# Expert products of a two-layer gated block: from products with 128 by 128 block-diagonal weights to eight small ones per batch, with the key rows stacked in pairs of batches before the weights are loaded

### What is the reference?

```python
def _L0_ffn_ref(x, switch_w, switch_b, w1, b1, w2, b2, w3, b3):
    B, S, D, E, TOPK, H = (8, 256, 256, 8, 2, 16)
    ...
    logits = x0 @ switch_w.T + switch_b            # one row of 8 logits per batch
    probs = jax.nn.softmax(logits, axis=-1)
    gate, top_idx = jax.lax.top_k(probs, TOPK)     # two experts per batch
    xh = x.reshape(b, s, H, DH).transpose(0, 2, 1, 3)
    ...
    h = jnp.einsum('bhsd,bkfd->bkhsf', xh, w1s) + b1s[:, :, None, None, :]
    h = jax.nn.gelu(h, approximate=False)
    o = jnp.einsum('bkhsf,bkdf->bkhsd', h, w2s) + b2s[:, :, None, None, :]
    o = (o * gate[:, :, None, None, None]).sum(axis=1)
    ...
    out = x + o
    return out @ w3.T + b3
...
x = x + jnp.tanh(g_xattn[0]) * _L0_xattn_ref(_layernorm(x, axis=-1), ctx_2048, mask_Bx1xS2_ff0)
x = x + jnp.tanh(g_ffn[0]) * _L0_ffn_ref(_layernorm(x, axis=-1), ...)
x = x + jnp.tanh(g_xattn[1]) * _L1_xattn_ref(_layernorm(x, axis=-1), ctx_2048, ctx_2048)
x = x + jnp.tanh(g_ffn[1]) * _L1_ffn_ref(_layernorm(x, axis=-1), L1_ffn_Wr, L1_ffn_br, L1_ffn_W1, L1_ffn_W2)
```

### What does the change do?

Pairs of heads get one 32 by 32 or 64 by 32 block of weights. For each batch `up` is eight products of 32 rows by 64 columns (four pairs of heads in each of two halves of the features, both experts side by side), each in its own part of the array, `down` is eight of 64 rows by 32 columns, and one gelu takes all of a batch from four PSUM banks. The bias b3 comes in by a product with a row of ones, and GpSimd's addition of it to x1 is gone. The keys' rests have a buffer of their own (krest), the keys of two batches are stacked by one DMA with runs twice as long, all of this is issued ahead of W1, and W1 and W2 are loaded and split later (W2 in four pieces between the exponentials of the second slot). Key transposes are moved ahead of some transposes of the norm, and VectorE and ScalarE take the query parts of batches 0 and 1 inside the expert loop.

```diff
-        x1b = sbuf("x1b", [P, T, D])
-        x3 = x1b
+        x3 = sbuf("x3", [P, T, D])
+        krest = x3[:].rearrange("p (b t) d -> p b (t d)", b=B)
         x1 = sbuf("x1", [P, T, D])
         x2 = x1
         cx = sbuf("cx", [P, T, D])
-        bd1, bd2 = (cx[:].rearrange("p t d -> p (t d)")[:, n * B * K0 * P:(n + 1) * B * K0 * P].rearrange(
-            "p (n h f) -> p n h f", n=B * K0, h=HC) for n in range(2))
+        up_w = cx[:].rearrange("p t d -> p (t d)")[:, 0:B * K0 * 2 * HD].rearrange("p (b k h f) -> p b k h f", b=B, k=K0, h=2)
+        down_w = cx[:].rearrange("p t d -> p (t d)")[:, B * K0 * 2 * HD:B * (K0 + 1) * 2 * HD].rearrange("p (b h d) -> p b h d", b=B, h=2)
...
+        hidden_heads = [route_t[:, 4 * S * n:4 * S * (n + 1)].rearrange("p (i s) -> p i s", i=4) for n in range(2)]
...
+            sp.wait_ge(ones_b_done, 1)
+            for g in range(2):
+                for n, done in enumerate((kh_done, km_done, kl_done)):
+                    sp.wait_ge(done, 2 * g + 2)
+                    if n == 0:
+                        sp.wait_ge(kT_ps, 2 * g + 2)
+                    for place in KEY_ROWS[n]:
+                        sp.dma_start(kst[HD * place:HD * (place + 1), g].rearrange("d j b c s -> d j (b c s)"),
+                                     kT[:, g, n].rearrange("p b s -> p (b s)")).then_inc(keys_stacked[g], 16)
+            sp.dma_start(kst_flat[KQ:KS].rearrange("r (n s) -> r n s", s=S), ones_b[:].unsqueeze(1).broadcast_to((3, B * H, S))).then_inc(key_ones, 16)
             sp.wait_ge(x1_done, B)
             sp.dma_start(raw_w, W1T.rearrange("p c n -> p (c n)")).then_inc(in_W1, 16)
...
-            sp.wait_ge(W1_high, 1)
-            sp.wait_ge(W1_low, 1)
-            sp.dma_start(raw_w, W2T.rearrange("p m n -> p (m n)")).then_inc(in_W2, 16)
...
+                if s == 0:
+                    sp.wait_ge(W1_high, 1)
+                    sp.wait_ge(W1_low, 1)
+                    sp.dma_start(raw_w, W2T.rearrange("p m n -> p (m n)")).then_inc(in_W2, 16)
...
-            pool.wait_ge(in_b3, 16)
-            link(nc.gpsimd.tensor_scalar(b3_s[:], b3_s[:], tg[:, 2:3], 0.0, ALU.mult, ALU.add))
-            pool.wait_ge(kl_done, B)
-            for b in range(B):
-                pool.wait_ge(x1_done, b + 1)
-                nc.gpsimd.tensor_tensor(tiles(x1b, b), tiles(x1, b), b3_s[:].unsqueeze(1).broadcast_to((P, TB, D)),
-                                        ALU.add).then_inc(x1b_done, 1)
+            for b in range(B):
+                inverse_std(2, b)
...
+            def second_low(n):
+                m = slice(2 * n, 2 * n + 2)
+                pool.wait_ge(W2_high, n + 1)
+                nc.gpsimd.tensor_tensor(W2_l[:, m, :].rearrange("p m n -> p (m n)"), raw_w[:, 2 * D * n:2 * D * (n + 1)],
+                                        W2_h[:, m, :].rearrange("p m n -> p (m n)").bitcast(F32), ALU.subtract).then_inc(W2_low, 1)
...
+            key_high(0)
             qxT_copy(3)
             yT_copy(0)
-            for b in range(1, B):
-                key_high(b - 1)
-                ln_apply(x1, 1, b).then_inc(y_done, 1)
-                yT_copy(b)
-            key_high(B - 1)
+            ln_apply(x1, 1, 1).then_inc(y_done, 1)
+            key_high(1)
+            yT_copy(1)
+            ln_apply(x1, 1, 2).then_inc(y_done, 1)
+            key_high(2)
+            yT_copy(2)
+            ln_apply(x1, 1, 3).then_inc(y_done, 1)
+            key_high(3)
+            yT_copy(3)
...
+            def expert_gelu(b):
+                act.wait_ge(up_ps, b + 1)
+                if b == 0:
+                    act.wait_ge(bias_picked, 1)
+                if b >= 2:
+                    act.wait_ge(down_ps, b - 1)
+                nc.scalar.activation(hidden_heads[b % 2], PS[:, 4:8, 0:S], ACT.Gelu, bias=b1x[:, b:b + 1]).then_inc(up_done, 1)
...
+            expert_gelu(0)
+            expert_gelu(1)
+            expert_gelu(2)
             query_norm(0)
-            expert_gelu(6)
-            expert_gelu(7)
+            expert_gelu(3)
+            query_high(0)
+            query_middle(0)
             query_norm(1)
-            for b in range(B):
-                query_high(b)
-                query_middle(b)
-                if b + 2 < B:
-                    query_norm(b + 2)
-            act.wait_ge(in_W2, 16)
-            nc.scalar.copy(W2_h[:].rearrange("p m n -> p (m n)"), raw_w).then_inc(W2_high, 1)
+            query_high(1)
+            query_middle(1)
+            query_norm(2)
+            query_high(2)
+            query_middle(2)
+            query_norm(3)
+            query_high(3)
+            query_middle(3)
+            act.wait_ge(in_W1, 16)
+            nc.scalar.copy(W1_h[:].rearrange("p c n -> p (c n)"), raw_w).then_inc(W1_high, 1)
+
+            def second_high(n):
+                act.wait_ge(in_W2, 16)
+                nc.scalar.copy(W2_h[:, 2 * n:2 * n + 2, :].rearrange("p m n -> p (m n)"), raw_w[:, 2 * D * n:2 * D * (n + 1)]).then_inc(W2_high, 1)
...
             def key_rest(b):
                 dve.wait_ge(kh_done, b + 1)
-                if b >= 2:
-                    dve.wait_ge(kl_done, b - 1)
-                nc.vector.tensor_tensor(rest[:, b % 2, :], PS[:, key_bank(b), :], kT[:, b, 0, :], ALU.subtract).then_inc(krest_done, 1)
+                nc.vector.tensor_tensor(krest[:, b, :], PS[:, key_bank(b), :], kT[:, b // 2, 0, b % 2, :], ALU.subtract).then_inc(krest_done, 1)
 
             def key_low(b):
                 dve.wait_ge(km_done, b + 1)
-                nc.vector.tensor_tensor(kT[:, b, 2, :], rest[:, b % 2, :], kT[:, b, 1, :], ALU.subtract).then_inc(kl_done, 1)
-
-            key_rest(0)
-            key_rest(1)
+                nc.vector.tensor_tensor(kT[:, b // 2, 2, b % 2, :], krest[:, b, :], kT[:, b // 2, 1, b % 2, :], ALU.subtract).then_inc(kl_done, 1)
+
+            for b in range(B):
+                key_rest(b)
             for b in range(B):
                 key_low(b)
-                if b + 2 < B:
-                    key_rest(b + 2)
...
+            def both_heads(to, weights):
+
+                return nc.vector.tensor_tensor(to, weights.unsqueeze(2).broadcast_to((P, weights.shape[1], 2, HD)),
+                                               parity[:].unsqueeze(1).unsqueeze(3).broadcast_to((P, weights.shape[1], 2, HD)), ALU.mult)
+
+            dve.wait_ge(cxp_done, B)
+            dve.wait_ge(vaug_done, 1)
+            dve.wait_ge(pick_ps, 1)
+            both_heads(up_w.rearrange("p b k h f -> p (b k) h f"), PS[:, 0, 0:B * K0 * HD].rearrange("p (n f) -> p n f", f=HD)).then_inc(expert_bd1, 1)
+            dve.wait_ge(pick_ps, 2)
+            nc.vector.tensor_copy(b1x[:], PS[:, 2, 0:B]).then_inc(bias_picked, 1)
+            dve.wait_ge(pick_ps, 3)
+            both_heads(down_w, PS[:, 1, 0:B * HD].rearrange("p (n f) -> p n f", f=HD)).then_inc(expert_bd2, 1)
+            dve.wait_ge(pick_ps, 4)
+            nc.vector.tensor_copy(b2x[:], PS[:, 3, 0:B])
...
+                nc.vector.scalar_tensor_tensor(y, PS[:, 0:C, 0:S], b2x[:, b:b + 1], y, ALU.add, ALU.add).then_inc(z_done, 1)
 
             residual_add(0)
             for b in range(B):
-                dve.wait_ge(x1b_done, b + 1)
+                if 2 <= b:
+                    query_rest(b - 2)
+                    query_low(b - 2)
                 dve.wait_ge(w3_ps, b + 1)
-                nc.vector.scalar_tensor_tensor(flat(tiles(x2, b)), PS[:, 2 + b % 2, :], tg[:, 2:3], flat(tiles(x1b, b)),
+                nc.vector.scalar_tensor_tensor(flat(tiles(x2, b)), PS[:, 2, :], tg[:, 2:3], flat(tiles(x1, b)),
                                                ALU.mult, ALU.add).then_inc(x2_done, 1)
                 dve.wait_ge(x2_done, b + 1)
                 for t in range(TB * b, TB * (b + 1)):
                     last = nc.vector.bn_stats(bn[:, t, :], x2[:, t, :])
-                n = mark(last)
+                link(last)
+                ln_finish(2, TB * b, TB)
                 if b + 1 < B:
                     residual_add(b + 1)
-                dve.wait_ge(dve_step, n)
-                ln_finish(2, TB * b, TB)
-                if b >= 2:
-                    query_rest(b - 2)
-                if b == 3:
-                    query_low(0)
-            query_low(1)
...
+            key_transposes(0)
             round_transposes(3)
             norm_transposes(0)
             cross(3)
-            for b in range(B):
-                if b >= 1:
-                    norm_transposes(b)
-                key_transposes(b)
+            key_transposes(1)
+            key_transposes(2)
+            norm_transposes(1)
+            key_transposes(3)
+            norm_transposes(2)
+            norm_transposes(3)
...
+            any_d = same_d[:].rearrange("p e d -> p (e d)")
+            first, second = (w.rearrange("p (b k) f -> p b k f", k=K0) for w in (pick1, pick2))
+            pe.wait_ge(picked, 1)
```

(107 more changed lines are left out.)

80 lines of the change are left out of this document (23 added, 57 removed).

### Where does the old version spend its time?

The page is one execution under the profiler, slowest core; times in us unless marked ns, Lnnn a source line. Parts: engine busy times, 40 slices in busy tenths (PEclk is TensorE's granted clock), DMA queues, the critical chain, the costliest instruction groups (busy, mean ns, idle before and its releaser), DMA issues.

```text
span 239.2 us, 4015 instructions
## 1 busy us (share of the span) xinstructions
PE 176.3 (74%) x1409; PEld 133.2 (56%) x1409; DVE 148.8 (62%) x414; ACT 108.4 (45%) x197; POOL 86.8 (36%) x155
## 2 busy tenths in 40 slices
PE   0029874733999642765996798988999799989994
PEld 0012343522887522432563565777869677778894
DVE  4979996189134463898782779694845534475311
ACT  0889746673424343260254366137453755530120
POOL 5740036034701111043144164166344744461342
PEclk9999998575699996875589599999999999999999
DMA  6790004039999256960001700000000000000001
GB/s 205 204 359 9 0 1 175 4 86 125 119 119 156 115 110 98 121 72 0 4 0 49 91 3 4 3 1 4 0 29 22 0 13 12 25 1 22 25 0 44
DMA packets 12662, 14.53 MB, mean 61 GB/s; under 512 B 2403, under 2 KB 12131, under 8 KB 12259
## 3 DMA queue, kind: packets, MB, share of 16 engines
q1 hardware_dynamic: 11459, 13.22, 30.0%
q10 hardware_dynamic: 1088, 1.05, 1.4%
q0 software_dynamic: 96, 0.01, 0.1%
HBM read 6.74 MB, written 1.05 MB: 33 GB/s over the span
## 4 chain that ended last, share of the span: by engine, by line
PE 43%; DVE 30%; ACT 11%; issue 6%; POOL 5%; DMA 3%; POOLq 0%; DVEq 0%; SPq 0%; ACTq 0%
PE PS L1211 5%; PE PS L1218 5%; DVE negm L812 5%; PE PS L1148 4%; PE PS L1113 3%; PE PS L1047 3%; PE PS L1057 3%; PE PS L1134 3%; PE PS L1110 3%; POOL g_l L459 2%; ACT xn L474 2%; DMA x<-in_x 2%; DVE bn L617 2%; PE PS L1184 2%; PE PS L979 2%
## 5 line engine op out<-in xcount | busy, mean ns | idle before, releaser
L583 ACT ACTIVATE prob<-PS 128x384 f32<-128x384 f32 x64 | 30.2, 491 | 38.8 <-PE PS L1135 37.3
L812 DVE TENSOR_REDUCE negm<-PS 128x2 f32<-128x512 f32 (+1 forms) x48 | 32.3, 687 | 11.9 <-PE PS L1113 11.6
L383 POOL TENSOR_SCALAR_AFFINE_SELECT prob<-prob 128x256 f32<-128x256 f32 x64 | 25.6, 410 | 34.3 <-ACT prob L583 34.2
L459 POOL TENSOR_TENSOR g_l<-cx,g_h 128x256 fp32r<-128x256 f32 x32 | 23.7, 747 | 30.1 <-DVE g_h L906 30.1
L401 POOL TENSOR_TENSOR rstd<-vare,half_neg 128x2 f32<-128x2 f32 x16 | 11.2, 702 | 53.4 <-DVE vare L613 53.4
L1110 PE MATMUL PS<-caus_b,ident_b 128*128 128x256 bf16 (+1 forms) x48 | 18.8, 392 | 14.1 <-DMA swT_s<-prob 6.8
L592 ACT ACTIVATE cx<-PS 128x256 f32<-128x256 f32 x32 | 12.3, 385 | 35.3 <-PE PS L1211 23.0
L1218 PE MATMUL PS<-W_h,g_h 128*128 128x256 f32 x64 | 21.2, 331 | 3.0 <-ACT cx L592 2.8
L906 DVE CAST g_h<-cx 128x256 fp32r<-128x256 f32 x32 | 10.8, 345 | 16.1 <-ACT cx L592 15.7
L1211 PE MATMUL PS<-wT_h,W_h 128*128 128x256 f32 x64 | 20.6, 322 | 0.0
L1218 PE MATMUL PS<-W_l,g_h 128*128 128x256 f32 x64 | 18.1, 282 | 0.0
(11 more groups left out here) (190 smaller groups left out, 450.4 us busy)
## 6 DMA issues: line engine op xcount, KB each, us to landing
kst<-prob SPq DMA_DIRECT2D x24, 128.0 KB, 8.8
swT_s<-in_swT SPq DMA_DIRECT2D x1, 2048.0 KB, 7.7
swT_s<-prob SPq DMA_DIRECT2D x12, 128.0 KB, 3.9
x<-in_W1T SPq DMA_DIRECT2D x1, 1024.0 KB, 4.8
x<-in_W2T SPq DMA_DIRECT2D x1, 1024.0 KB, 14.6
out<-x SPq DMA_DIRECT2D x8, 128.0 KB, 1.7
yT<-prob SPq DMA_DIRECT2D x6, 128.0 KB, 6.0
swT_s<-q3T SPq DMA_DIRECT2D x6, 128.0 KB, 4.3
```

What stands on the lines that cost most here:

```text
L383: return nc.gpsimd.affine_select(out=ap, in_=ap, pattern=pattern, base=base, channel_multiplier=mul, compare_op=op, fill=fill)
L459: nc.gpsimd.tensor_tensor(g_l[:, m, :], gT[:, n % 2, :], g_h[:, m, :].bitcast(F32), ALU.subtract).then_inc(g_low, 1)
L583: nc.scalar.activation(prob[:, u % NPROB, :], PS[:, 3 + u % 2, 0:S + P], ACT.Exp, scale=ATT_SCALE).then_inc(exp_done, 1)
L812: nc.vector.tensor_reduce(to, PS[:, n % 2, :].rearrange("p (h k) -> p h k", k=keys), AX.X, ALU.max, negate=True).then_inc(max_done, 1)
```

### How fast was the old version?

| what | before |
| --- | --- |
| median of 3 runs | 241.63 us |
| profiled execution, its own time | 241.0 us |
| span of its core in the profile | 239.2 us |
| TensorE (PE) busy | 176.3 us, 74% |
| VectorE (DVE) busy | 148.8 us, 62% |
| ScalarE (ACT) busy | 108.4 us, 45% |
| GpSimd (POOL) busy | 86.8 us, 36% |
| moved by DMA | 14.53 MB |

### What happened to the run time?

New time over old: 0.963, so faster.

The changed kernel took 235.79 us (median of four executions, 231.76 to 236.99) beside 241.31 us for the kernel before. Two of the four, 236.41 and 236.99 us, lie over 1.5% above the fastest and are left out of the ratio, which rests on 231.76 and 235.17 us: 0.963, 95% interval 0.953 to 0.973, faster by 3.7%. On the 241.63 us of before that is 232.7 us. The profiled execution is the one of 236.41 us: its mean granted clock was 0.855, where the other three had 0.868 to 0.896, so its later stages show more of the low clock than theirs.

A forecast was written before the change was run, and what follows sets the result against it. The prediction took the serial stretch up to the first row scores at 94.15 us as the bound: 16 to 17 us saved there, 2 to 3 us given back, giving 227.5 us, range 221 to 235.

The forecast's parts named there:

- The earlier start of the experts: Ahead of the expert loop: experts start some 5.5 us earlier, less 0.5 us for extra picks.
- Eight parts run at once: In the expert loop: strips of the array overlap, so eight parts make up and down about 0.8 us each.
- The loop's new period: In the expert loop: bound by mix, x2, statistics and the residual, with waits 4.9 us a batch.
- Its old period: In the expert loop before the change: about 6.2 us a batch.
- the last x2: At the end of the expert loop: written from 87.46 us before, it should come some 12 us earlier.
- a lower clock between the small products: In the expert loop: TensorE's clock drops while it waits between small products, counted within the 2 to 3 us given back.
- The wait for query rows: Between last x2 and first row scores: queries split inside the loop hide most of a 6.80 us wait, saving about 4 us.
- What is given back: Lower clock between small products and W2's split in the second slot cost 2 to 3 us.
- The way to slower: In the expert loop: row-strip products run serially at 0.43 us each, period near 10 us, time about 252 us; slower 0.04.

### Why was the prediction right in direction and too large in size?

**The main cause.** The kernel is faster because its first row scores start at 82.3 us instead of 94.2 us, and that comes mostly from two things that are not the eight products. One is the freed stretch ahead of the experts: with the shared buffer of the key rests, the order of transposes and copies, and GpSimd's additions put back together, the kernel took 238.9 us, a ratio of 0.983 to the original (0.973 to 0.994) where the whole change has 0.963, and the row scores started 5.0 us later than in the changed kernel. The other is that the queries of the first two batches are split inside the expert loop: with these splits moved behind it, the kernel took 236.3 us, ratio 0.976 (0.968 to 0.985), and the row scores started 4.5 us later. With the expert products alone put back to full 128 by 128 ones it took 235.2 us, ratio 0.970 (0.963 to 0.978), whose interval overlaps that of the change (0.953 to 0.973). The row scores then came 1.4 us later, little more than the 0.9 us by which two profiles of the same code differ. Of the 3.7 points of gain about 2.0 go with the first (0.983 less 0.963), about 1.3 with the second and about 0.7 with the third, each known only to 1.2 to 1.4 points: the first stands clear of zero, the second barely, the third does not. What the stacking of keys in pairs, the smaller spread of the weights and the bias product are worth was not tried alone.

**The earlier start of the experts: right.** The prediction had 5.0 us (5.5 less 0.5 for extra picks). The first up product came at 54.0 instead of 59.4 us, 5.4 us earlier. VectorE's 7.09 us wait for ScalarE's parts of the keys became 1.15 us. A subtraction of 32 columns with two inputs from memory fell from 1.19 to 0.19 us once GpSimd was idle beside it, and with GpSimd's four additions put back it took 0.70 us. The Trainium skill, GPSIMD Engine Reference, section 8 Key points, says that GpSimd shares its SBUF interfaces with VectorE and contends with VectorE instructions that have two SBUF inputs; these three durations agree.

**Eight parts run at once: right.** The prediction gave up and down 0.8 us each per batch; they take 0.62 and 0.59 us at full clock. In the original four fp32 products of 256 columns took 1.73 us, so eight one after another would be 3.5 us. The Trainium skill, TensorEngine Tiling (Array Packing), section Key Properties, says that different tiles can load weights and multiply in parallel; the 0.62 us agree, for row strips as well as column strips.

**The loop's new period: right. Its old period and its first batch: wrong.** 4.9 us a batch was forecast and the x2 steps (the gated addition that ends a batch) follow each other at 4.83 us (64.47, 69.31, 74.14, 78.97). But the last x2 was to come 12 us earlier and came 8.5 us earlier (78.97 against 87.46). With 5.0 us ahead of the experts, and three steps at 4.9 instead of 6.2 us (3.9 us), the 12 us leave 3.1 us for the first batch. Two of these parts missed. The steps of the original were 5.19, 5.58 and 6.19 us, so 6.2 us is only the last of them, and the three steps gained 2.5 us:

```profile
70.50 0.75 DVE L788 SCALAR_TENSOR_TENSOR x<-PS,tg,x1b 128x512 f32<-128x512 f32 x1 [2.70 <-PE PS L1067]
75.69 0.75 DVE L788 SCALAR_TENSOR_TENSOR x<-PS,tg,x1b 128x512 f32<-128x512 f32 x1 [2.35 <-PE PS L1067]
81.27 0.75 DVE L788 SCALAR_TENSOR_TENSOR x<-PS,tg,x1b 128x512 f32<-128x512 f32 x1 [1.73 <-PE PS L1067]
```

And the first batch, from its first up product to its x2, took 10.5 us instead of 11.1, a gain of 0.6 us. This is where the lower clock struck. TensorE was granted 0.50 of full speed, its 1.2 GHz level, from 48 to 64.4 us, after gaps of 0.8 to 2.4 us in the transposes and the routing: the first mix took 3.78 us instead of 1.99, and the bias row with it 2.07 instead of 1.12. The original began its experts at 0.50 too, but came out of it sooner (us; the granted clock is the third number from the end):

```profile
58.00:62.00 4.00, 3.39 (x9) 2.62 (x9) 2.86 (x7) 0.45 (x1) 1.28 (x1) 0.50 1.14 120
62.00:66.00 4.00, 4.00 (x16) 3.35 (x16) 0.00 (x0) 2.30 (x4) 3.28 (x1) 0.79 1.17 117
66.00:70.00 4.00, 4.00 (x20) 3.53 (x19) 0.75 (x1) 1.38 (x2) 0.00 (x0) 1.00 1.17 127
```

The small products left TensorE waiting 1.4 us for a gelu between its first two groups and stayed at 0.50 for 10.4 us after the first of them. With full products put back into the changed kernel TensorE was busy without a break from 54 us, the clock was full from 58 us, and the first batch took 12.6 us from its first up product (52.8 us) to its x2, the x2 only 0.9 us later than with the small products, although each product group took longer. With extra products in the gaps the granted clock was 0.82 from 48 to 56 us and 0.96 to 62 us, the first mix took 1.99 us, the first batch 7.1 us, and the first x2 came 4.1 us earlier. The prediction had named a lower clock between the small products, but only inside the 2 to 3 us of everything that is given back.

**The wait for query rows: right in size, but it had become the limit.** 4 us were forecast to be saved between the last x2 and the first row scores; this stretch was 6.7 us and is 3.3 us, 3.4 us less. What the prediction missed is that the DMA engines are busy nearly all the way from 41 to 88 us of the changed kernel (118 GB/s from 48 to 64.4 us), with keys, then the megabyte of W1, then the queries. So whatever TensorE gains ahead of that is kept only up to the landing of the rows. With TensorE's gaps filled the last x2 was 2.4 us earlier and the row scores still started at 82.4 us, after 4.55 us of waiting; with full products put back it was 3.8 us later and they started at 83.7 us with no such wait. That is where the shorter expert loop went: of its 3.8 us, 1.4 us reached the row scores. With W1 loaded after the query rows the wait fell to 0.37 us and the row scores started at 80.8 us.

**What is given back: too small.** 2 to 3 us were forecast, with the clock in the loop among them. In the profiled execution the lead of 11.9 us at the first row scores is 4.5 us at the end of the span (234.7 against 239.2). Three parts can be placed:

- 2.1 us in the row stage, from the first row scores to the first exponential (24.9 us against 22.8). The rest of batch 2's query was moved from the first step of that stage to the third; ScalarE waits 5.6 us for it, makes the last query norm only behind it, and TensorE waits 2.7 us for that norm. The granted clock is also lower in this stage, 0.57 against 0.65. Of the six kernels tried with one thing altered, five keep these orders and show 24.4 to 25.3 us. The sixth, with the query splits behind the loop, keeps VectorE's order and ScalarE's wait of 5.7 us, but its ScalarE makes the last norm ahead of that wait: TensorE does not wait for the norm, the clock is 0.65, and the stage takes 22.4 us. So the place of the norm in ScalarE's order goes with the loss, with the clock behind it; that order alone wasn't tried, and how the 2.1 us divide stays open.
- 1.8 us in the second slot, from the first exponential to the first division of the outputs (17.0 us against 15.2, at nearly the same clock, 0.77 and 0.79). The pieces in which GpSimd splits the feed-forward weight W2 here, 1.25 us each, hold up its masks of the probabilities. With the pieces moved one slot on, the stretch took 14.8 us; in all kernels that keep them there it took 17.0 to 18.3 us.
- 1.8 and 1.7 us in the third slot and behind it. These go mostly with the profiled execution: of the six altered kernels five have at most 0.1 us of the last part, and four none of the other. The granted clock there was 0.74 from 126.5 to 146.3 us and 0.91 from 146.3 to 165 us. In the original it was 0.88 from 134.5 to 152.5 and 1.00 after that. Why this execution got it was not settled; it fits the scatter of 231.8 to 237.0 us among executions.

By the ratio, 232.7 us, the gain is 9 us where 14 were forecast (227.5 us). It lies inside the range of 221 to 235 us, by the width of the range and not by the sum: the lead at the row scores was 4 to 5 us smaller than the 16 to 17 us added up. The plain median of four, 235.79 us, is just outside: the range allowed less of the clock's scatter than there is. The way to slower, products in different row strips running one after another with 252 us, did not occur: the eight of up took 0.62 us together.

### What carries over to other kernels?

When a loop is made shorter, ask what the stage behind it waits for besides the loop: here the small products ended the loop 3.8 us earlier and the next stage began 1.4 us earlier, as the busy DMA engines had not brought its rows. Moving one load behind these rows brought that stage 1.5 us forward, where filling TensorE's gaps brought it none. Work that is spread in small pieces over an idle engine still has to fit between that engine's own steps in the chain; 1.25 us pieces beside masks of 0.4 us did not. And small operations that look cheap in count can be the serial stretch: removing a contender beside them, a shared buffer and an order of transposes and copies, tried together, brought the row scores 5.0 us forward, where eight products at once in the array brought 1.4 us.

### What did the runs show of the hardware that was not expected?

- Stacking keys by runs twice as long did not move the DMA engines' rate: 118 to 120 GB/s in the changed kernel, 120 GB/s from 58 to 62 us in the original, with the engines busy all the time in both.
- The load of W1 takes 4.8 us to land where it is issued ahead of the keys, in the original, and 24.1 us behind them, in the changed kernel. The list of DMA issues of each page (KB each, us to landing), the original first:

```profile
x<-in_W1T SPq DMA_DIRECT2D x1, 1024.0 KB, 4.8
```

```profile
x<-in_W1T SPq DMA_DIRECT2D x1, 1024.0 KB, 24.1
```

- An fp32 product with one row of weights is no cheaper for it: the bias row of 512 columns takes 1.05 to 1.12 us at full clock (two records), where four full products of 256 columns take 1.73, and all eight parts of up 0.62. It lies mostly under VectorE's statistics.
- A loop of many short products does not always hold the clock. In the changed kernel it did, at 1.00 from 66 to 78 us. With the gaps ahead of it filled the clock was near full up to 62 us, with TensorE busy all the time from 56 us, and fell to 0.64 in the next 4.8 us, in which TensorE was busy for 4.22 us; the second mix took 3.68 us. With the query splits behind the loop the second mix took 3.34 us.
